# Gate rows for the mixture-of-experts layers: broadcast over the partitions by DMA instead of by selector matmuls

**Profiler page.** One profiled execution on the slowest core, in us unless ns is written; L12 is line 12 of the kernel. 1 busy time (PEld: TensorE's weight loads), 2 busy tenths in 40 slices (PEclk: granted clock), 3 DMA queues, 4 the chain that ended last, 5 costly groups with the idle time before them and its releaser, 6 DMA issues. The chain is left out here.

```text
span 802.2 us, 12672 instructions
## 1 busy us (share of the span) xinstructions
PE 648.3 (81%) x3619; PEld 464.2 (58%) x3634; DVE 407.5 (51%) x916; ACT 340.8 (42%) x669; POOL 370.0 (46%) x555
## 2 busy tenths in 40 slices
PE   1688899845499999478898885518989999999997
PEld 1456666523377777256665653416868658658742
DVE  2455677547544444467767663573223343343364
ACT  1256676643387787145556654202223113113210
POOL 2356565435287787545544440743545135125200
PEclk9899999976599999659979897556999999999999
DMA  2462335400000000022222220000000000000000
GB/s 83 104 194 71 74 75 141 145 16 0 1 0 2 0 0 0 23 53 67 60 61 66 63 73 14 0 0 1 1 1 1 0 14 1 0 14 1 0 14 13
DMA packets 46595, 29.00 MB, mean 36 GB/s; under 512 B 6208, under 2 KB 45136, under 8 KB 45648
## 3 DMA queue, kind: packets, MB, share of 16 engines
q1 hardware_dynamic: 46544, 28.39, 13.2%
HBM read 10.54 MB, written 1.05 MB: 14 GB/s over the span
## 5 line engine op out<-in xcount | busy, mean ns | idle before, releaser
L1027 POOL TENSOR_TENSOR z_low<-hw,z_high 128x512 fp32r<-128x512 f32 x64 | 81.9, 1284 | 139.5 <-ACT z_high L1113 139.5
L902 POOL TENSOR_TENSOR z_low<-hw,z_high 128x512 fp32r<-128x512 f32 x64 | 82.7, 1293 | 34.8 <-ACT z_high L940 32.9
L1113 ACT ACTIVATE z_high<-hw 128x512 fp32r<-128x512 f32 x64 | 40.2, 632 | 134.5 <-DVE hw L1062 134.4
L1062 DVE TENSOR_TENSOR hw<-tT,bank 128x512 f32<-128x512 f32 x64 | 43.6, 686 | 93.0 <-PE bank L1140 83.9
L440 DVE TENSOR_REDUCE negm<-bank 128x4 f32<-128x512 f32 x128 | 82.3, 683 | 16.8 <-PE bank L512 15.9
L385 ACT ACTIVATE pt<-bank 128x512 f32<-128x512 f32 x128 | 69.8, 595 | 35.4 <-PE bank L519 35.2
L875 PE MATMUL bank<-z_high,proj_high 128*128 128x512 f32 x192 | 77.7, 404 | 5.8 <-POOL z_low L1027 5.8
L876 PE MATMUL bank<-z_high,proj_low 128*128 128x512 f32 x192 | 77.4, 403 | 0.0
L877 PE MATMUL bank<-z_low,proj_high 128*128 128x512 f32 x192 | 77.0, 401 | 0.0
L929 DVE TENSOR_TENSOR hw<-hs,bank 128x512 f32<-128x512 f32 x64 | 44.0, 688 | 60.3 <-POOL z_low L902 47.7
L519 PE MATMUL bank<-q2exp,kd 128*128 128x512 f32 x128 | 56.2, 493 | 18.6 <-ACT pt L385 10.4
(11 more groups left out here) (197 smaller groups left out, 1368.0 us busy)
## 6 DMA issues: line engine op xcount, KB each, us to landing
kexp<-kd SPq DMA_DIRECT2D x128, 64.0 KB, 2.1
q2exp<-q SPq DMA_DIRECT2D x128, 64.0 KB, 2.1
proj<-in_proj SPq DMA_DIRECT2D x3, 1024.0 KB, 5.1
ctxc<-in_ctxT SPq DMA_DIRECT2D x32, 64.0 KB, 2.1
ew<-in_ew SPq DMA_DIRECT2D x2, 1024.0 KB
x_res<-in_x SPq DMA_DIRECT2D x1, 1024.0 KB, 4.9
proj_o<-in_proj SPq DMA_DIRECT2D x1, 1024.0 KB, 5.2
out_y<-x_res SPq DMA_DIRECT2D x4, 256.0 KB, 2.5
```

The costliest lines, as they stand in the source:

```text
L902: eng.tensor_tensor(k.zl[v % Z][:], k.hw[v % 2][:], r2(k.zh[v % Z][:]), ALU.subtract).then_inc(low_r, 1)
L1027: pool.tensor_tensor(k.zl[e % Z][:], k.hw[e % 2][:], r2(k.zh[e % Z][:]), ALU.subtract).then_inc(low_r, 1)
```

**Timings so far.**

| what | value |
| --- | --- |
| time, median of 3 runs (lowest to highest) | 805.72 us (801.64 to 805.95) |
| profiled execution: span (its own time is not listed apart) | 802.2 us |
| PE, PEld busy | 648.3 us (81%), 464.2 us (58%) |
| DVE, ACT, POOL busy | 407.5, 340.8, 370.0 us |
| experts 0, experts 1 | about 214 to 325 us, 545 to 802 us |
| DMA moved | 29.00 MB, mean 36 GB/s |

**Computes.**

```python
# layer 0: 8 experts, hidden size 256, two experts per token get a weight
w = jax.nn.softmax(masked, axis=1)
eh = jax.nn.silu(jnp.einsum('td,edh->teh', t, ew1) + eb1[None])
eo = jnp.einsum('teh,ehd->ted', eh, ew2) + eb2[None]
y = t + jnp.einsum('te,ted->td', w, eo)
...
# layer 1: 16 experts, each with a q, k, v and o projection of 128 x 128
def moe_proj(p):
    y = jnp.einsum('nc,ech->neh', x, p)
    return jnp.einsum('ne,neh->nh', w, y)
q = moe_proj(q_proj).reshape(b, t, -1)      # k and v likewise
...                                         # attention of one head: o
z = jnp.einsum('ne,nh->enh', w, o)
out = jnp.einsum('enh,ehc->nc', z, o_proj)
```

**Change tried.** Each gate row is copied to 128 partitions by one DMA whose source is a single row of `wT`, read 128 times, into one of eight buffers `wb` in SBUF. A buffer is loaded again once the product that read it is done. VectorE multiplies by that buffer instead of by a PSUM bank. The selector matrices and their matmuls go. In the router the gates are no longer split into two fp32r parts: they stay fp32, and are turned by fp32 transposes. The core of the diff:

```diff
+RING = 8
...
-    k.wT, k.wpad = sb("wT", [128, B * S], F32R), sb("wpad", [128, B, 128], F32R)
+    k.wT, k.wpad = sb("wT", [128, B * S]), sb("wpad", [128, B, 128])
+    k.wb = [sb(f"wb{m}", [128, GW]) for m in range(RING)]
...
+def row_of(k, g, e):
+    return k.wT[e:e + 1, g * GW:(g + 1) * GW].unsqueeze(1).broadcast_to([1, 128, GW])
...
-            rows = lambda first: k.ident[:, first:first + E].unsqueeze(2).broadcast_to([128, E, 128])
-            SEL = k.sel1 if n else k.sel0
-            dve.tensor_tensor(SEL[:], rows(0), rows(E), ALU.add).then_inc(sel_r, 1)
...
-            link(dve.tensor_tensor(ex, ex, wide(k.rn[:, 1, :]), ALU.mult))
             dve.wait_ge(pad_r, 1)
-            link(dve.tensor_copy(k.wpad[:, :, 0:E], ex))
-            dve.tensor_tensor(k.wpad[:, :, E:2 * E], ex, r2(k.wpad[:, :, 0:E]), ALU.subtract).then_inc(wpad_r, 1)
+            dve.tensor_tensor(k.wpad[:, :, 0:E], ex, wide(k.rn[:, 1, :]), ALU.mult).then_inc(wpad_r, 1)
...
-                    mm = pe.matmul(TR[g][:, t * S:t * S + S], k.wpad[:, g * GT + t, :], k.identr[:],
-                                   start=True, stop=True)
+                    mm = pe.transpose(TR[g][:, t * S:t * S + S], k.wpad[:, g * GT + t, :], k.ident[:])
...
 # experts0
+        @block.sync
+        def _(sp):
+            for g in range(G):
+                for e in range(E0):
+                    if g:
+                        sp.wait_ge(hw_r, HC * ((g - 1) * E0 + e + 1))
+                    sp.dma_start(k.wb[e][:], row_of(k, g, e)).then_inc(wb_r[e], 16)
...
-                        after(dve, wb_r, g * E0 + e + 1)
+                        dve.wait_ge(wb_r[e], g * 16 + 16)
...
-                    dve.tensor_tensor(k.hw[c][:], k.hs[c][:], WB[e % 2][:], ALU.mult).then_inc(hw_r, 1)
+                    dve.tensor_tensor(k.hw[c][:], k.hs[c][:], k.wb[e][:], ALU.mult).then_inc(hw_r, 1)
...
-                            pe.matmul(WB[e % 2][:], k.sel0[:, e, :], k.wT[:, bass.ds(g * GW, GW)], start=True,
-                                      stop=True).then_inc(wb_r, 1)
...
 # experts1: o = 0 for q, k, v and o = 1 for the output projection
+    ORDER = [(g - o, o, e) for g in range(G + 1) for o in range(2) if 0 <= g - o < G for e in range(N)]
+    place = {what: use for use, what in enumerate(ORDER)}
...
+            def broadcast(g, e, use):
+                sp.dma_start(k.wb[use % RING][:], row_of(k, g, e)).then_inc(wb_r[use % RING], 16)
+            for use, (g, o, e) in enumerate(ORDER):
+                if use >= RING:
+                    og, oo, oe = ORDER[use - RING]
+                    sp.wait_ge(oz_r if oo else z_r, og * N + oe + 1)
+                broadcast(g, e, use)
...
-                        dve.tensor_tensor(k.hw[e % 2][:], src, WB[e % 2][:], ALU.mult).then_inc(z_r, 1)
+                        dve.tensor_tensor(k.hw[e % 2][:], src, k.wb[use % RING][:], ALU.mult).then_inc(z_r, 1)
...
-                    dve.tensor_tensor(k.hs[e % 2][:], k.oT[:], WB[e % 2][:], ALU.mult).then_inc(oz_r, 1)
+                    dve.tensor_tensor(k.hs[e % 2][:], k.oT[:], k.wb[use % RING][:], ALU.mult).then_inc(oz_r, 1)
...
-            def weights(bank, e, g, done):
-                pe.matmul(bank[:], k.sel1[:, e, :], k.wT[:, bass.ds(g * GW, GW)], start=True, stop=True).then_inc(done, 1)
```

More of the change, by code:

```diff
@@ L98, in setup @@
     k.iota = sb("iota", [128, E1])
-    k.sel0 = sb("sel0", [128, E0, 128], F32R)
-    k.sel1 = sb("sel1", [128, E1, 128], F32R)
     k.mhalf = sb("mhalf", [128, B])
@@ L141, in setup @@
               (k.ew1[:], a["ew1"]), (k.eb1[:], a["eb1"]), (k.ew2[:], a["ew2"]),
-              (k.eb2[0:E0, :], a["eb2"]), (k.eb2[E0:2 * E0, :], a["eb2"]),
+              (k.eb2[0:E0, :], a["eb2"]),
               (k.sim[:], a["sim"]), (k.gates[:], everywhere("gates")),
@@ L676, in route @@
     (stat_r, mv_r, rstd_r, pchain_r, chain_r, t_r, kept_r, tt_r, ttc_r, th_r, tl_r, hr_r, hrc_r, lg_r, rn_r, pad_r,
-     for_exp, exped, wpad_r, turned, out_r, high_r, low_r, sel_r, sq_r, n2_r, n2c_r, sn_r, gate_r) = map(sem, (
+     for_exp, exped, wpad_r, turned, out_r, high_r, low_r, sq_r, n2_r, n2c_r, sn_r, gate_r) = map(sem, (
         "stat", "mv", "rstd", "pool_chain", "dve_chain", "t", "x_plus_t", "tT", "tT_out", "tT_high", "tT_low",
         "router_up", "router_silu", "logits", "row_norm", "wpad_zero", "for_exp", "exped", "wpad", "w_turned", "wT",
-        "w_high", "w_low", "selectors", "sim_squared", "sim_norm2", "sim_norm2_out", "sim_normed", "gate_exp"))
+        "w_high", "w_low", "sim_squared", "sim_norm2", "sim_norm2_out", "sim_normed", "gate_exp"))
     E = E1 if n else E0
@@ L741, in _ @@
             norm(G - 1)
-            dve.memset(r2(k.wpad[:]), 0.0).then_inc(pad_r, 1)
-            rows = lambda first: k.ident[:, first:first + E].unsqueeze(2).broadcast_to([128, E, 128])
-            SEL = k.sel1 if n else k.sel0
-            dve.tensor_tensor(SEL[:], rows(0), rows(E), ALU.add).then_inc(sel_r, 1)
+            dve.memset(k.wpad[:], 0.0).then_inc(pad_r, 1)
             if n == 0:
@@ L886, in experts0 @@
     sem = lambda s: k.sem(f"X0_{s}")
-    WB, U, Y, T = k.bank[0:2], k.bank[2:4], k.bank[4], k.bank[5]
-    wb_r, u_r, silu_r, hw_r, high_r, low_r, down_r, y_r, yc_r, yt_r, res_r = map(sem, (
-        "wB", "up", "silu", "weighted", "high", "low", "down", "y", "y_copied", "yT", "residual"))
+    U, Y, T = k.bank[2:4], k.bank[4], k.bank[5]
+    wb_r = [sem(f"wB{m}") for m in range(RING)]
+    u_r, silu_r, hw_r, high_r, low_r, down_r, y_r, yc_r, yt_r, res_r = map(sem, (
+        "up", "silu", "weighted", "high", "low", "down", "y", "y_copied", "yT", "residual"))
     N = E0 * HC
@@ L964, in down @@
                             stand(pe, yc_r, g)
-                        pe.matmul(Y[:], k.eb2[0:2 * E0, :], r2(k.wT[0:2 * E0, bass.ds(g * GW, GW)]), start=True, stop=False)
+                        pe.matmul(Y[:], k.eb2[0:E0, :], k.wT[0:E0, bass.ds(g * GW, GW)], start=True, stop=False)
                     pe.wait_ge(low_r, u + 1)
@@ L972, in body @@
                     if not end:
-                        if c == 0:
-                            after(pe, hw_r, u - 2)
-                            pe.matmul(WB[e % 2][:], k.sel0[:, e, :], k.wT[:, bass.ds(g * GW, GW)], start=True,
-                                      stop=True).then_inc(wb_r, 1)
                         after(pe, silu_r, u - 1)
@@ L1005, in experts1 @@
     sem = lambda s: k.sem(f"X1_{s}")
-    QKV, WB, A, M, O = k.bank[0:3], k.bank[3:5], k.bank[5], k.bank[6], k.bank[7]
-    (wb_r, z_r, high_r, low_r, used_r, qkvc_r, qkv_r, owb_r, oz_r, oused_r, s_r, max_r, nms_r, exp_r, sum_r, p_r,
+    QKV, A, M, O = k.bank[0:3], k.bank[5], k.bank[6], k.bank[7]
+    wb_r = [sem(f"wB{m}") for m in range(RING)]
+    (z_r, high_r, low_r, used_r, qkvc_r, qkv_r, oz_r, oused_r, s_r, max_r, nms_r, exp_r, sum_r, p_r,
      pt_r, ptc_r, vn_r, vnc_r, o_r, oc_r, oT_r, oTc_r, out_r, put_r, sent_r) = map(sem, (
-        "qkv_wB", "qkv_z", "qkv_high", "qkv_low", "qkv_used", "qkv_copied", "qkv", "o_wB", "o_z", "o_used", "scores",
+        "qkv_z", "qkv_high", "qkv_low", "qkv_used", "qkv_copied", "qkv", "o_z", "o_used", "scores",
         "max", "neg_max", "exp", "sum", "probs", "probsT", "probsT_copied", "v_turned", "v_copied", "o", "o_copied",
@@ L1016, in _, with send @@
         def _(sp):
-            with sp.Fori(0, G) as g:
-                stand(sp, put_r, g + 1)
-                sp.dma_start(a["out"][:, bass.ds(g * GT, GT), :], k.x[:, bass.ds(g * GT, GT), :]).then_inc(sent_r, 16)
+            def send(g):
+                sp.wait_ge(put_r, g + 1)
+                sp.dma_start(a["out"][:, g * GT:(g + 1) * GT, :], k.x[:, g * GT:(g + 1) * GT, :]).then_inc(sent_r, 16)
+            def broadcast(g, e, use):
[5 more added lines that the diff above has]
+                broadcast(g, e, use)
+                if o == 0 and e == N - 1 and g >= 2:
+                    send(g - 2)
+            send(G - 2)
+            send(G - 1)
             sp.wait_ge(sent_r, 16 * G)
@@ L1058, in body @@
                         v = g * N + e
-                        dve.wait_ge(wb_r, v + 1)
+                        use = place[g, 0, e]
+                        dve.wait_ge(wb_r[use % RING], 16 * (use // RING + 1))
                         after(dve, low_r, v - 1)
                         src = k.tT[:, bass.ds(g * GT, GT), :].rearrange("p t s -> p (t s)")
-                        dve.tensor_tensor(k.hw[e % 2][:], src, WB[e % 2][:], ALU.mult).then_inc(z_r, 1)
+                        dve.tensor_tensor(k.hw[e % 2][:], src, k.wb[use % RING][:], ALU.mult).then_inc(z_r, 1)
                     if g != 0:
@@ L1078, in body @@
                     v = (g - 1) * N + e
-                    dve.wait_ge(owb_r, v + 1)
+                    use = place[g - 1, 1, e]
+                    dve.wait_ge(wb_r[use % RING], 16 * (use // RING + 1))
                     after(dve, oused_r, v - 1)
```

(7 more changed lines are left out.)

**Forecast.** Both expert stages were taken to wait for DMA: 160 broadcasts x 10 us = 1,600 us in place of 368, beside 434 us elsewhere, gave 2,034 us. Predicted 2,030 us, range 1,500 to 2,350; slower 0.91.

**After the run.** Change in run time: +125.6%.

The kernel became 2.26 times as slow: 1,820.69 us (median of 4 runs, 1,813.82 to 1,826.72) against 805.84 us before (4 runs); the ratio is 2.2562, 95% interval 2.2451 to 2.2672. The span of the profiled run is 1,811.9 us.

The account below looks back on a forecast made before the run.

Parts of the forecast that it names:

- throughput, not latency, would decide: Both expert phases: issuing eight transfers ahead hides only latency; rows are consumed every 3.5 and 2.0 us, so transfers must match.
- the ring of eight: Broadcast buffers in both expert phases: eight transfers can be issued ahead, hiding latency but not throughput.
- the 128 reads would be served nearly one at a time: Each broadcast in the expert phases: all packets read one partition, so about 10 us a row, 1,600 us for 160.
- bounds of 0.7 and 11.2: Time of one broadcast, from the result store's 87 ns packets: 0.7 us sixteen side by side, 11.2 us one after another.
- some overlap where one row gives way to the next: Successive broadcasts in the expert phases: reads partly overlap at each change of row, within the estimate of about 10 us.
- The sum of 1,975 us: Whole kernel's time if each broadcast takes the 9.6 us estimated from the skill's 27.2 GB/s a port.
- The way to the other side: Expert phases: one partition serves many readers at once, transfers of about 1 us hide, kernel near 790 us; faster 0.06.
- that wait in the router: A VectorE operation reading two SBUF tensors waited 4.14 us for a GpSimd one's end; so under 60.7 us would return.

**Why the prediction was right.**

The main cause of the measured 1,820.69 us is that each broadcast reads 256 KB out of one SBUF partition, and reads of one partition, or of its neighbours in a group of four (0 to 3, 4 to 7 and so on), come out at 27 GB/s, though the 16 DMA engines are busy for 87% of the time: 9.7 us a row. With the same 160 transfers read from 128 partitions instead (the products then take no gates), and nothing else changed, the kernel took 815.5 us and a transfer landed in 2.3 us. With the gate rows only moved four partitions apart it took 1,236.72 us.

- That throughput, not latency, would decide, and the ring of eight would not help: right. A row was needed every 2.0 to 3.5 us and came every 8.5. VectorE's waits for broadcasts came to 984 us in experts 1. The ring was not even full in effect: a landing of 27.7 us is a little over three rows' worth, and SyncE was held 9.6 us (median) in a DMA instruction that takes 0.465 us when the source is spread over 128 partitions.
- That the 128 reads would be served nearly one at a time, about 10 us a row between bounds of 0.7 and 11.2: right in kind and 1.4 us too long. The two phases took 287 + 1,094.9 us for 160 rows, 8.6 us each; 1,382 us in place of the 1,600 forecast. These 218 us account for the 209 us by which 2,030 us was too high; the 434 us of the other phases were 430. The bound of 11.2 us was 128 times the 87 ns of engine time that a 2 KB packet took in a store from all partitions; one path passes such a packet every 9.7/128 = 0.076 us. No row before the change tied the one figure to the other, so that the bound lay so near is in part luck.
- That there would be some overlap where one row gives way to the next: right, but not at every row. Steps of about 9.7, 9.7, 9.7 and 3.4 us repeat; only where partition 3 gives way to 4, 7 to 8, and so on, do two rows flow together. With partitions 0 to 3 and 4 to 7 in turn, every row overlaps and takes 4.9 us; with 0 to 3 and 32 to 35 in turn, none does, and a row takes 9.6 us.
- The Trainium skill, "SBUF — State Buffer" (Door 1), gives 27.2 GB/s to a port (eight partitions) and puts partitions p and p + 32 on the same one and p + 64 on another; the estimate worked out from it was 9.6 us a row. The traces agree: 27 GB/s and 9.7 us, 9.64 us a row with p and p + 32 in turn, 4.98 us with p + 64 in the turn. The sum of 1,975 us worked out from that estimate left the overlap at the borders out.
- The way to the other side, quick broadcasts that hide and a kernel near 790 us: the condition did not hold, and the time forecast for it was too good as well. With quick broadcasts (the same transfers from 128 partitions) 815.5 us were measured, 1.2% above the kernel before. The selector matmuls gave back 16 us in experts 1 (257 to 240.8), but experts 0 lost 26 (111 to 137): there the product, with two SBUF operands, took 1,069 ns on average in place of 688, since the 25 of 64 that started during a GpSimd subtraction ended 0.55 us after it. The forecast had seen that wait in the router and sized it too small. That the operand's place is the cause is read from the rows (with one operand in PSUM, 41 products that started so took 0.69 us) and was not tried alone. The Trainium skill, "SBUF — State Buffer" (Who interferes with whom), says that a VectorE operation with two SBUF inputs waits for a GpSimd operation that reads SBUF and was issued first; the 25 late products agree.

**What to carry to other kernels.**

A DMA's cost depends on where its source lies, not only on its bytes: one row read for all 128 partitions is a 9.7 us transfer per 256 KB, though a transfer of the same size and packets from 128 partitions lands in 2.3 us. Where a row must be broadcast often, a matmul of 0.48 us on average, as before the change, is cheap; if DMA must do it, rows in flight should alternate between groups of four partitions that do not share a path, as p and p + 4 or p + 64 but not p and p + 32 (4.8 to 5.0 us a row here). Before taking an operand out of PSUM, look at what GpSimd does at that moment: here 25 of 64 products then took 1.67 us on average in place of 0.69.

**What the runs showed of the hardware that was not expected.**

A busy DMA share says little of traffic: 87% busy moved 32 GB/s in the changed kernel, and 38% busy moved 144 GB/s with a spread source. With each gate row in a group of its own (partitions four apart), only about two flowed at a time (57 GB/s, against 54 for two paths); why is open. The store of the result, queued behind the broadcasts, landed in 18.8 us (median) in place of 2.5.
